# Bucket one-hots and readback comparison read their column numbers from a PSUM bank

**Profile.** The page is one execution under the profiler, slowest core; times in us unless marked ns, Lnnn a source line. Parts: engine busy times, 40 slices in busy tenths (PEclk is TensorE's granted clock), DMA queues, the critical chain, the costliest instruction groups (busy, mean ns, idle before and its releaser), DMA issues. The chain is left out here.

```text
span 7155.2 us, 155723 instructions
## 1 busy us (share of the span) xinstructions
PE 6441.1 (90%) x41379; PEld 4779.0 (67%) x41379; DVE 5004.5 (70%) x19601; ACT 2429.4 (34%) x4587; POOL 4850.4 (68%) x4852
## 2 busy tenths in 40 slices
PE   3999999999998999999999999989999999998755
PEld 2666666666665777777777777777777777777623
DVE  8677777777776777766666666666666676666687
ACT  2555555556554333321112111111111111110154
POOL 3777777777775777777777777777777777772000
PEclk5999999999998999998889889998898898998887
DMA  5444444444444333335554444544545455556511
GB/s 171 145 122 137 123 136 126 133 129 129 132 127 128 112 112 112 114 98 152 142 143 144 133 142 142 147 137 136 142 141 144 129 147 142 142 148 190 159 54 38
DMA packets 557552, 944.50 MB, mean 132 GB/s; under 512 B 152813, under 2 KB 351722, under 8 KB 556938
## 3 DMA queue, kind: packets, MB, share of 16 engines
q1 hardware_dynamic: 378154, 574.21, 28.7%
q0 software_dynamic: 179296, 369.11, 16.6%
HBM read 576.33 MB, written 359.99 MB: 131 GB/s over the span
## 5 line engine op out<-in xcount | busy, mean ns | idle before, releaser
L1832 POOL DMA_INDIRECT sorted_rows<-p_out,p_sidx x3128 | 3177.5, 1016 | 1049.0 <-issue 930.6
L1210 POOL DMA_INDIRECT wgot<-y_parts,widx x1650 | 1593.0, 965 | 563.1 <-issue 502.1
L1292 PE MATMUL wdense_ps<-yb,wcounts 128*128 128x384 bf16 x8036 | 1653.7, 326 | 0.9 <-issue 0.9
L1440 ACT CAST wcounts<-wcounts_ps 128x686 bf16<-128x686 f32 x1476 | 1245.6, 844 | 870.4 <-PE wcounts_ps L1246 847.3
L1884 PE MATMUL p_back_ps<-p_back_hot,p_back 128*128 128x128 f32 x8000 | 1111.8, 298 | 33.2 <-DVE p_back_hot L2122 31.9
L1292 PEld LDWEIGHTS wdense_ps<-yb,wcounts 128*128 128x128 bf16 x8036 | 786.4, 98 | 458.9 <-issue 2.3
L1884 PEld LDWEIGHTS p_back_ps<-p_back_hot,p_back 128*128 128x128 f32 x8000 | 1021.5, 208 | 96.8 <-DVE p_back_hot L2122 41.8
L2087 DVE TENSOR_SCALAR p_hot<-p_ends_ps,p_wbase 128x512 f32<-128x512 f32 x782 | 585.1, 748 | 630.8 <-PE p_ends_ps L1860 598.3
L1868 PE MATMUL p_filt_ps<-p_wg,p_attr 64*128 64x128 f32 x6256 | 1009.5, 307 | 0.5 <-DMA p_attr<-in_attr_t 0.5
L1868 PEld LDWEIGHTS p_filt_ps<-p_wg,p_attr 64*128 64x128 f32 x6256 | 846.7, 207 | 185.4 <-issue 183.1
L1877 PE MATMUL p_values_ps<-p_window,p_hot 128*128 128x128 f32 x6256 | 932.3, 297 | 2.0 <-ACT p_window L2245 2.0
(11 more groups left out here) (250 smaller groups left out, 6243.3 us busy)
## 6 DMA issues: line engine op xcount, KB each, us to landing
p_back<-sorted_rows SPq DMA_DIRECT2D x500, 516.0 KB
p_attr<-in_attr_t SPq DMA_DIRECT2D x782, 128.0 KB
sorted_rows<-zeros SPq DMA_DIRECT2D x39, 2515.5 KB
sorted_rows<-p_out,p_sidx POOLq DMA_INDIRECT x3128
wgot<-y_parts,widx POOLq DMA_INDIRECT x1650
p_rows<-rows_tab SPq DMA_DIRECT2D x782, 2.0 KB
y_parts<-yb SPq DMA_DIRECT2D x7, 1344.0 KB, 5.7
p_window_in<-v_tab SPq DMA_DIRECT2D x131, 64.0 KB
```

The lines of the kernel that those rows point to most:

```text
L1210: pool.indirect_dma_start(out=got[:, par, t, :], out_offset=None, in_=y_parts, in_offset=bass.IndirectOffsetOnAxis(ap=idx[:, par, t:t + 1] ...
L1292: m = pe.matmul(sums_ps[:, par, 0:3 * P], counts[:, at, :], yb[:, at, :, :].rearrange("p n f -> p (n f)"), start=at == 0, stop=at == 2 * Y ...
L1440: act.copy(counts[:, half * YH:(half + 1) * YH, 2 * j * SPAN:(2 * j + 2) * SPAN].rearrange("p b (t d) -> p t b d", d=SPAN), counts_ps[:, b ...
L1832: pool.indirect_dma_start(out=sorted_rows, out_offset=bass.IndirectOffsetOnAxis(ap=sidx[:, g, k:k + 1], axis=0), in_=rows[:, g, k, :], in_ ...
```

**Starting point.**

| what | value |
|---|---|
| median of three executions | 7165.46 us (7154.27 to 7166.27) |
| the profiled execution, its span | 7157.31 us, 7155.2 us |
| busy: TensorE, VectorE, ScalarE, GpSimd | 90%, 70%, 34%, 68% of the span |
| the stage's first and last `bucket_hots` start | 2302.3 us, 6473.5 us |
| first and last `back_hots` start | 3222.4 us, 6713.4 us |
| mean granted TensorE clock | 0.911 |

**Computes.**

```python
# 12,500 nodes, 400,000 edges, 128 features; x1 = layernorm(x + graph convolution)
def _L1_gnn_ref(atomic_embedding, f_ij, pair_indices, Wg, Wi, bi, Wj, bj, Wv, bv, gate, ...):
    idx_i = pair_indices[0]            # src, in no order
    idx_j = pair_indices[1]            # dst, sorted
    x = sp(atomic_embedding)
    g = f_ij @ Wg.T
    u = sp(x @ Wi.T + bi)
    msg = sp(x[idx_j] @ Wj.T + bj) * g
    u = u + jax.ops.segment_sum(msg, idx_i, num_segments=x.shape[0])
...
```

**Change tried.**

`iota_ps` is a new name for the first 128 columns of `filled_ps`, a PSUM bank that holds nothing until the last region has closed. It is filled once with the numbers 0 to 127 in f32. `bucket_hots` reads it, broadcast, in place of `ramp`, the f16 copy in SBUF with two edges side by side; that copy is no longer made. `back_hots` reads it in the regions' chunks; in the last readback it still reads `iota` from SBUF, as the bank is overwritten then. The other operand of both comparisons stays in SBUF.

```diff
+            iota_ps = filled_ps[:, :, :].rearrange("p r b -> p (r b)")[:, 0:P]
...
-                    dve.tensor_copy(last_h[:, :], last_f[:, :])
-                    for n in range(GT // 2):
-                        m = dve.tensor_copy(ramp[:, n, :, :], iota[:, 0:NT].unsqueeze(2).to_broadcast([P, NT, 2]))
-                    m.then_inc(consts, 1)
+                    dve.tensor_copy(iota_ps, iota)
+                    dve.tensor_copy(last_h[:, :], last_f[:, :]).then_inc(consts, 1)
...
                     def bucket_hots(c, g):
-                        dve.tensor_tensor(bucket_hot[:, g % 2, :, :, :], ramp[:, :, :, :],
+                        dve.tensor_tensor(bucket_hot[:, g % 2, :, :, :],
+                                          iota_ps[:, 0:NT].unsqueeze(2).unsqueeze(1).to_broadcast([P, GT // 2, NT, 2]),
...
-                    def back_hots(n, k, loads):
+                    def back_hots(n, k, loads, nodes=iota):
...
-                        dve.tensor_tensor(back_hot[:, k % 2, :, :], iota[:, :].unsqueeze(1).to_broadcast([P, K, P]),
+                        dve.tensor_tensor(back_hot[:, k % 2, :, :], nodes.unsqueeze(1).to_broadcast([P, K, P]),
...
                                     back_hots(first_back + k, k, c - (region_from[region] + 1) + (
-                                        (region - 1) * (per - 1) + 1))
+                                        (region - 1) * (per - 1) + 1), iota_ps)
```

**Outcome.** Run time went down by 1.6%.

The changed kernel takes 7037.77 us, median of four executions (7035.73 to 7040.26), against 7160.41 us of the kernel before beside it (7154.27 to 7166.27): a ratio of 0.9835, 95% interval 0.9823 to 0.9846. It is faster by 123 us.

What follows compares the result with a forecast made beforehand. The prediction took GpSimd's scatter issues and gaps to bound regions 1 to 4. From 7165 us it took 100 us (135 less 35 for TensorE) and added 15 us for region 0: 7080 us, between 7035 and 7130 us.

Steps and rivals of the forecast that it cites:

- GpSimd sets the pace: Regions 1 to 4: 2437 scatter issues (2497.5 us) and the gaps before them (742.9 us) fill the whole 3,240 us.
- each issue loses 0.055 us on average, 135 us in all: Regions 1 to 4: issues averaging 1.025 us should all fall to 0.97 us, about 135 us over 2437 issues.
- an operation with one operand in PSUM does not hold an issue: GpSimd issues starting with VectorE's products, which read one PSUM operand, take 0.97 us; both changed comparisons should behave likewise.
- the price of a held issue: A GpSimd issue starting inside a readback comparison takes 1.81 us, ending 0.84 us after it; undisturbed 0.97 us.
- the bucket comparison would grow from 0.36 to about 0.57 us: VectorE's bucket comparison, f32 from PSUM: 0.2 us more a group, some 165 us over 782 groups.
- this was to cost 15 us net: Region 0, where GpSimd waits for VectorE's products: of 33 us of slower bucket comparisons, some 15 us net shows.
- TensorE, close behind, would take back 35 us of the gain: Regions 1 to 4: TensorE, 90% busy, takes back part where its clock is low, put at 35 us, leaving 100 us.
- The way to a slower kernel: Pace passes to the VectorE-TensorE loop: 165 us against at most 135 us regained, about 7195 us; slower by over 0.2%: 0.07.

**Why the prediction was right.**

The main cause of the gain is that GpSimd's scatter issues, which set the pace of regions 1 to 4, are no longer held by VectorE's readback comparison. An issue that starts while VectorE compares two operands in SBUF, more than some 0.05 us after the comparison's own start, waits until the comparison is over; with one operand in PSUM it does not wait. In regions 1 to 4 the issues lost 113.9 us at the readback comparison before the change and 0.1 us after it. With only the readback comparison moved to PSUM the kernel takes 7033.8 us, all of the gain, against 7156.1 us before on that chip; with both comparisons back in SBUF, in the shapes, types and lengths of the change, it takes 7216.4 us.

That GpSimd sets the pace, and that each issue loses 0.055 us on average, 135 us in all: right. The issues' mean fell from 1.025 to 0.968 us, and regions 1 to 4 became 132 us shorter.

That an operation with one operand in PSUM does not hold an issue, as the products already showed: right. After the change an issue that started inside the 1.22 us readback comparison took 0.97 us. The prediction read the price of a held issue from one of 1.81 us; the issues at a readback comparison in fact took from 0.97 us to 2.02 us, by when they started in it, and the sum came out right because it used the mean over all issues.

That the bucket comparison would grow from 0.36 to about 0.57 us: measured 0.565 us. In region 0, where GpSimd also waits for VectorE's products, this was to cost 15 us net, and region 0 became 16.7 us longer.

That TensorE, close behind, would take back 35 us of the gain: this term was mis-sized, and is most of the 42 us between the forecast 7080 and the measured 7038 us; of the rest, 5 us are that the kernel before took 7160 and not 7165 us. The measured time lies only 3 us above the lower end of the stated range, 7035 us. Nothing was taken back: the 2,400 gaps between issues stayed at 0.305 us. TensorE's 90% busy was read as a limit, but in regions 1 to 4 its share still rose from 92% to 94%, and it waited 241 us for the bucket comparison before and waits 168 us after. VectorE had 407 us of waits there until an older scatter had landed, which were only GpSimd's own pace coming back. With the readback comparison alone moved 272 us of them were left, and with the longer bucket comparison as well 103 us: the longer comparison went into those.

The way to a slower kernel, in which the pace passes to the loop of VectorE and TensorE and the kernel takes 7195 us, did not come about: GpSimd's issues and their gaps still fill regions 1 to 4. What the prediction missed is that the two comparisons are not equal: the bucket comparison's part of the change, made alone, takes 7172.8 us, 0.19% slower than before, since region 0 pays 16 us for it and in regions 1 to 4 the readback comparison holds more issues instead (133 us in place of 114). Beside the readback's part it regains about 8 us in regions 1 to 4 and costs 16 us in region 0; the full change, 7040.1 us on that chip, is a little behind the readback's part alone, 7033.8 us.

The Trainium skill, "SBUF — State Buffer", section "SBUF: two separate sides", names the place: VectorE and GpSimd share a pair of SBUF ports, which a VectorE operation with two SBUF inputs locks against a GpSimd operation that reads SBUF, and the other "fully blocks". The runs agree: with both operands in SBUF the issues lost 124 us at the readback comparison, with one in PSUM 0.1 us, at the same length of 1.225 us.

**What to carry to other kernels.**

Where an engine issues work back to back and its mean instruction is a little longer than its shortest, look in the timeline at what other engines do during the long ones: here 57 ns an issue were 132 us. An operand that never changes can be kept in PSUM so that a long VectorE operation no longer holds GpSimd; do it for the operation that holds the most issues, and leave those that pay for it with a slower form where other engines wait for VectorE. A busy share of 90%, and a wait that only passes on the bottleneck's pace, are no limit by themselves: count what is left of the waits before a term is subtracted for them.

**What the runs showed of the hardware that was not expected.**

The hold works both ways, but not alike, and which way it goes is settled in the first 0.05 us. Two meetings of a readback comparison with two SBUF operands and an issue, from the timeline of the kernel before:

```profile
4502.17 1.29 DVE L2122 TENSOR_TENSOR p_back_hot<-iota_w,p_back 128x1024 f32<-128x1024 f32 x1
4502.21 0.97 POOL L1832 DMA_INDIRECT sorted_rows<-p_out,p_sidx  x1 [0.30 <-DVE p_sidx L2107]
...
5439.07 1.22 DVE L2122 TENSOR_TENSOR p_back_hot<-iota_w,p_back 128x1024 f32<-128x1024 f32 x1
5439.12 2.02 POOL L1832 DMA_INDIRECT sorted_rows<-p_out,p_sidx  x1 [0.30 <-issue]
```

In that trace an issue that started 0.04 us after the comparison, or earlier, took 0.97 us, and the comparison ran up to 1.30 us instead of 1.225 us. At 0.05 us both outcomes occur. An issue that started 0.06 us after it, or later, with more than 0.13 us of the comparison still to run, ended 0.84 us after the comparison did. So VectorE lost at most 0.08 us to an issue, while an issue lost up to 1.05 us to VectorE (2.02 less 0.97 us). The Trainium skill, "SBUF — State Buffer", section "SBUF: two separate sides", has the lock held for the whole instruction by whichever starts first; here that is so for VectorE's operation and not for GpSimd's 0.97 us.

Taking one holder of a shared path away need not give its time back: with the bucket comparison alone moved to PSUM, its 22 us were gone, but the unchanged readback comparison held 95 more issues (286 in place of 191) and cost 19.5 us more. The bucket comparison was also 0.2 us longer there, and which of the two shifted the issues is not shown.
